# Loading x by 32 indirect transfers from GpSimd in place of eight plain ones from SyncE

**Trace summary.** One profiled execution on the slowest core, in us unless ns is written; L12 is line 12 of the kernel. 1 busy time (PEld: TensorE's weight loads), 2 busy tenths in 40 slices (PEclk: granted clock), 3 DMA queues, 4 the chain that ended last, 5 costly groups with the idle time before them and its releaser, 6 DMA issues. The chain is left out here.

```text
span 1337.7 us, 17180 instructions
## 1 busy us (share of the span) xinstructions
PE 1158.8 (87%) x5107; PEld 873.1 (65%) x5107; DVE 1007.9 (75%) x1655; ACT 734.9 (55%) x976; POOL 338.9 (25%) x365
## 2 busy tenths in 40 slices
PE   3378836999999999965799999999987799999998
PEld 2145425888888888843466666666656688888886
DVE  7579956899899989987556556655662489999997
ACT  2369966887887888842133343343342455555553
POOL 2000003555555555532011111111121111111110
PEclk9679967999999999976599999999997899999999
DMA  3010010000000000000000000000004000000000
GB/s 81 5 60 0 0 46 18 0 1 0 0 0 0 0 0 0 0 6 1 0 1 1 1 1 0 0 0 0 0 1 117 1 0 9 8 8 8 8 8 16
DMA packets 26903, 13.56 MB, mean 10 GB/s; under 512 B 8696, under 2 KB 25840, under 8 KB 26864
## 3 DMA queue, kind: packets, MB, share of 16 engines
q1 hardware_dynamic: 26864, 13.08, 3.5%
HBM read 10.98 MB, written 2.10 MB: 10 GB/s over the span
## 5 line engine op out<-in xcount | busy, mean ns | idle before, releaser
L995 POOL PARTITION_BROADCAST e_gb<-e_rows x192 | 260.6, 1359 | 557.4 <-DVE e_hg L920 214.4
L916 DVE TENSOR_TENSOR hg<-hg,e_gb 128x1024 f32<-128x1024 f32 x128 | 170.9, 1336 | 40.1 <-ACT hg L873 24.6
L873 ACT ACTIVATE hg<-e_p_up,b1T 128x512 f32<-128x512 f32 x256 | 162.5, 687 | 69.6 <-PE e_p_up L73 67.7
L934 DVE TENSOR_TENSOR e_g_lo<-hg,e_g_hi 128x1024 fp32r<-128x1024 f32 x128 | 156.1, 1220 | 4.3 <-ACT e_g_hi L883 2.5
L1364 PE MATMUL p_o<-ex,va 128*128 128x512 f32 (+3 forms) x512 | 152.0, 440 | 1.6 <-ACT ob_den L1453 1.5
L873 ACT ACTIVATE e_hg<-e_p_up,bT 128x512 f32<-128x512 f32 x128 | 81.2, 686 | 125.1 <-PE e_p_up L73 113.1
L1444 ACT ACTIVATE ex<-p_st 128x1280 f32<-128x1280 f32 x64 | 79.3, 1238 | 120.4 <-PE p_st L1354 119.7
L883 ACT ACTIVATE e_g_hi<-hg 128x1024 fp32r<-128x1024 f32 x128 | 135.7, 1060 | 3.9 <-DVE hg L916 3.9
L1525 DVE TENSOR_REDUCE mxs<-p_s 128x1 f32<-128x128 f32 x240 | 101.0, 484 | 46.4 <-PE p_s L1319 46.3
L1364 PEld LDWEIGHTS p_o<-ex,va 128*128 128x128 f32 x512 | 94.3, 192 | 55.2 <-issue 33.7
L1276 POOL TENSOR_SCALAR_AFFINE_SELECT ex<-ex 128x384 f32<-128x384 f32 x64 | 34.2, 535 | 336.0 <-ACT ex L1444 336.0
(11 more groups left out here) (333 smaller groups left out, 2469.5 us busy)
## 6 DMA issues: line engine op xcount, KB each, us to landing
xres<-in_L_attn_x_dram SPq DMA_DIRECT2D x8, 256.0 KB, 5.0
hg<-in_L_ffn_w_dram SPq DMA_DIRECT2D x1, 2048.0 KB, 8.4
w_raw<-in_L_ffn_w_dram SPq DMA_DIRECT2D x4, 512.0 KB, 6.0
out_dram<-xres SPq DMA_DIRECT2D x8, 256.0 KB, 2.3
wr<-in_L_ffn_W_dram SPq DMA_DIRECT2D x1, 1024.0 KB, 5.5
az<-in_L_ffn_A_dram SPq DMA_DIRECT2D x12, 32.0 KB, 3.6
wg_raw<-in_L_attn_W_g_dram SPq DMA_DIRECT2D x1, 288.0 KB, 3.4
br<-in_L_ffn_B_dram SPq DMA_DIRECT2D x2, 128.0 KB, 5.8
```

Of the source, the lines that this page charges most:

```text
L873: last = nc.scalar.activation(h[:, e % 2, c, :], p_up[:, e % B, c, :], act_fn, bias=bias_up[:, e, c:c + 1])
L916: nc.vector.tensor_tensor(g[:, e % 2, :, :], h[:, e % 2, :, :], gb[:, e % 2, :].unsqueeze(1).broadcast_to([P, 2, T]), ALU.mult).then_inc(s ...
L934: nc.vector.tensor_tensor(g_lo[:, e % BUFS, :, :], g[:, e % 2, :, :], raw(g_hi[:, e % BUFS, :, :]), ALU.subtract).then_inc(s_lo, 1)
L995: pool.partition_broadcast(gb[:, e % 2, :], rows_in[row:row + 1, (e // ROWS) % 2, :], channels=P).then_inc(s_gb, 1)
```

**Old kernel.**

| What | Value |
|---|---|
| Measured time, median of two | 1334.1 us |
| Time of the profiled execution (its span) | 1337.7 us |
| TensorE busy | 1158.8 us (87%) |
| VectorE busy | 1007.9 us (75%) |
| ScalarE busy | 734.9 us (55%) |
| GpSimd busy | 338.9 us (25%) |
| DMA, all queues | 13.56 MB in 26903 packets, mean 10 GB/s |

**Reference program.**

```python
x = L0_attn_x                                  # (8, 512, 128) float32
xn = _layernorm(x, axis=-1)
x = x + _L0_attn_ref(xn, ...) + _L0_ffn_ref(xn, ...)   # linear scan mixer; 16 experts, top 4
xn = _layernorm(x, axis=-1)
x = x + _L1_attn_ref(xn, ...) + _L1_ffn_ref(xn, ...)   # causal attention; 8 experts, top 2
return x
```

**Patch.** The eight transfers of SyncE go. GpSimd numbers the rows with an `iota` into a tile `token` (element p, k holds 128k + p), zeroes the second half of `xres`, waits for both, and issues 32 indirect transfers, each of which fetches 128 rows of 512 bytes by the numbers in one column of `token`. The transfers of blocks 16 to 31 add what they fetch to the zeroed tile. All this stands ahead of GpSimd's other work in this stage. The semaphores are the same four, with eight blocks each; each now counts eight transfers, not two.

```diff
+        token = sb("token", [P, NB], I32)
+        s_token = sem("tokens_numbered")
...
                     @block.sync
                     def _(sp):
-                        if x_loads:
-                            for n in range(N):
-                                sp.dma_start(xres[:, n * J:(n + 1) * J, :],
-                                             x_in[n].rearrange("(j p) d -> p j d", p=P)).then_inc(s_xload[n // 2], 16)
                         sp.wait_ge(s_rwz, 1)
...
                     @block.gpsimd
                     def _(pool):
+                        if x_loads:
+                            pool.iota(token[:], pattern=[[P, NB]], base=0, channel_multiplier=1).then_inc(s_token, 1)
+                            pool.memset(xres[:, NB // 2:NB, :], 0.0).then_inc(s_token, 1)
+                            pool.wait_ge(s_token, 2)
+                            for k in range(NB):
+                                gathered = bass.IndirectOffsetOnAxis(token[:, k:k + 1].bitcast(mybir.dt.uint32), 0)
+                                rows = x_in.rearrange("n t d -> (n t) d")
+                                if k < NB // 2:
+                                    pool.indirect_dma_start(xres[:, k, :], None, rows,
+                                                            gathered).then_inc(s_xload[k // (2 * J)], 16)
+                                else:
+                                    pool.indirect_dma_start(xres[:, k, :], None, rows, gathered,
+                                                            compute_op=ALU.add).then_inc(s_xload[k // (2 * J)], 16)
                         pool.memset(r.c2[:], 0.0).then_inc(r.s_c2z, 1)
                         aside["gpsimd"](pool)
...
                                 if k % (2 * J) == 0:
-                                    dve.wait_ge(s_xload[k // (2 * J)], 2 * 16)
+                                    dve.wait_ge(s_xload[k // (2 * J)], 2 * J * 16)
```

**Outcome.** The kernel now needs 4.5% more time.

| | Time | Against before |
|---|---|---|
| before | 1334.1 us (2 runs) | |
| after | 1394.63 us (1393.26 and 1396.0) | 1.0451, interval 1.0425 to 1.0477; +60.5 us |

The first of these two runs is the profiled one: its span is 1391.3 us, 2.0 us under its time.

What follows compares the result with a forecast made beforehand. The prediction took the first 20 us to be bound by x; start at 12.9 us, 35 us of issues and 2.3 us landing made x 38 us later, so 1334.1 + 38 = 1372 us, range 1352 to 1396.

Steps and rivals of the forecast that it cites:

- The place of the change: First 20 us: all statistics precede the first normalisation and TensorE is otherwise idle, so later x delays the end nearly fully.
- The start: GpSimd before its first transfer: iota pays the 9.97 us first-instruction idle, then a 1.75 us fill; transfers start about 12.9 us.
- The price of an issue: GpSimd's 32 indirect issues: 1.1 us each, 35 us in all, between bounds of 0.73 and 1.36 us (23 to 44 us).
- the accumulation should hide behind the issuing: Adding transfers: no extra time expected, since transfers are issued slower than the DMA engines moved x before.
- an issue cost over 1.7 us: GpSimd's indirect issues: a price above this was named as one way for the time to go above the range.
- The last statistics: VectorE after the last transfer lands at 50.3 us: statistics end at about 50.6 us, 38 us later than before.
- Later stages unchanged: Everything after x: the 38 us lateness was added to 1334.1 us, with no term for a change in later stages.

**Why the direction was right and the size too small.**

**The main cause.** The kernel became 60.5 us slower (1334.1 to 1394.6 us, ratio 1.0451, interval 1.0425 to 1.0477). About 51 us of it are the lateness of x: GpSimd hands over 32 indirect transfers one after another, 16 that do not add every 1.25 us and 16 adding ones every 1.84 us, and everything later waits for the last block. The last statistics end at 63.2 us, before it was 12.6 us. The rest, some 9 us, comes nearly all from the 128 bytes per partition of the tile of row numbers, allocated ahead of the router's, the mixer's and the experts' tiles, which it moves. With that tile alone, unused, the kernel before took 1343.96 us against 1336.19 us, 7.8 us more. With the whole change but the tile allocated last it took 1387.3 us, 51.1 us over the kernel before on the same chip, which is the lateness of x and no more.

**The place of the change, right.** The forecast said that all of x must be there before the first normalisation and that TensorE has nothing else to do, so lateness counts nearly in full. With all 32 indirect transfers plain, that is without adding, x was 38.9 us late and the time 47.2 us longer; with half of x fetched by such plain ones and the rest loaded by SyncE, 22.5 and 32.8 us. The difference is about the same fixed part each time, 8 to 10 us. One microsecond of the lateness is given back on the way: VectorE's `a_rstd`, behind the statistics, lasted 1.35 us before and ended with GpSimd's fill of `gT` (16.12 and 16.08 us), and 0.18 us after the change, where that fill was already done. So the first normalisation is 49.7 us late and the experts' first matmul 49.6 us (256.7 against 207.1 us).

**The start, right in kind and a little too long.** The forecast read an idle stretch of 9.97 us ahead of GpSimd's affine_select as a cost of its first instruction beyond the fills, which iota would pay instead. It did: iota stood behind 7.42 us of idle time, and the affine_select, 53 us later, behind 0.16 us. The first transfer began at 10.15 us, forecast 12.9. With eight direct transfers issued by GpSimd and no iota, the stretch (9.31 us) stood ahead of the affine_select again, so a direct transfer does not pay it.

**The price of an issue, too low for the adding half.** This is the term that was mis-sized. The forecast took 1.1 us for every indirect transfer, adding or not, 35 us in all, between SyncE's 0.73 us for a plain issue and GpSimd's 1.36 us for a broadcast. Measured: 16 x 1.25 + 16 x 1.84 = 49.4 us. The plain half is 2.4 us over the forecast, the adding half 11.8 us. The sentence "the accumulation should hide behind the issuing" had the wrong picture: it looked at the DMA engines, which had time enough (while the adding transfers are issued, from 30.5 to 59.8 us, their mean busy share is 0.29), but adding holds the issuer itself, 1.54 us in place of 0.94. Replacing the adding transfers by plain ones and dropping the fill of half of `xres` brought x 11.7 us forward and the time down to 1381.28 us, with the transfers at 0.94 to 0.96 us each, the first alone at 1.30. By the profile's packets an adding transfer of 128 rows is 144 packets, a plain one 32. That more packets mean more work for GpSimd fits these two, but packets alone do not set the price: a direct transfer of 256 KB from GpSimd is 80 packets and takes it 0.78 us, less than the 32 packets of an indirect one. Why adding takes longer stays open. The forecast also said that the time would pass its range if an issue cost over 1.7 us; by its own sum that needs 1.84 us on average, and the average was 1.54.

**The last statistics, too short.** The forecast gave 0.3 us between the landing of the last transfer and the end of its statistics, enough for one block. VectorE waits for eight blocks at a time, and the statistics of the last eight took 1.65 us.

**GpSimd's rows end before the data are there.** They end after 0.94 or 1.54 us, while landing takes a median of 2.9 us from the issue. This agrees with the Trainium skill, page "Perfetto Trace Analysis", section "DMA Instruction — SWDGE (GPSIMD)", by which the end of such an instruction in the profile is the end of writing descriptors and not of moving data. The Trainium skill, page "DMA: Bandwidth & Descriptors", section "Anatomy of one DMA — SWDGE (gpsimd) path", calls the time for making descriptors small and variable, with many of them made before their cost shows. That fits the direct transfers here (0.78 us of GpSimd for 256 KB) and not the indirect ones (0.94 us for 64 KB, 1.54 us with adding, plus 0.30 us between); for them the measurement decides.

**Later stages unchanged, wrong.** The forecast carried the lateness of x to the end as if nothing else could differ, and did not look at the new tile in the diff, by which the change reaches far beyond the first 20 us. Both experts' stages grew by 3 to 4 us each. In the stretch where TensorE is the limit and the granted clock is full, it did 872 matmuls in 200 us in place of 880. The kernel before with only the unused tile shows it, and the whole change with the tile allocated last does not (both stages as long as before, 387.5 and 288.5 us, and 880 matmuls again).

**The sum.** Start -2.8, issues +14.2, landing and statistics of the last eight +1.2 give 50.6 us for x in place of 38; with the 7.8 us that the tile cost by itself that is 58.4 us, measured 60.5. The forecast of 1372 us with a range up to 1396 held the time only at its upper end, and that it did is in part luck: the issues were forecast 14 us too short, and the tile's cost was no term of the sum at all.

**What stays open.** Which of the moved tiles matters, by how many bytes, and by what mechanism TensorE loses 0.9%. Only one shift, 128 bytes, was tried. `x_hi`, `x_lo`, `gT` and the identity lie ahead of the new tile and did not move, so their own place is not the cause; their distance to the moved tiles is not ruled out. VectorE's product was faster in the shifted layout (1312 ns against 1376) while TensorE got slower, so it isn't that product that held TensorE up. The last microsecond or two of each sum lies within the spread of the runs.

**What to carry to other kernels.**

Count indirect transfers by the number of issues: on the path to the first use of the data each one here (128 rows, 64 KB) costs GpSimd over a microsecond, and one that adds half as much again, so ask whether the rows are contiguous and one direct transfer would do. A transfer that adds is paid for by its issuer even where the DMA engines are idle most of the time. Where a diff adds a small tile ahead of others, tight matmul stages behind it can change in length (here by about 1%, for the worse), so test the tile alone, or allocate it last, before crediting the difference to the idea.

**What the runs showed of the hardware.**

- An unused 128 bytes per partition, allocated behind the first eight tiles and ahead of the rest, cost 7.8 us of 1336 (ratio 1.0057, interval 1.004 to 1.0075); TensorE, busy all the time at the full granted clock, did 0.9% fewer matmuls.
- GpSimd is held 0.94 us by an indirect transfer of 128 rows of 512 bytes, 1.54 us if it adds, and 0.78 us by a direct transfer of 256 KB; 0.30 us pass between two indirect ones. The packets are 32, 144 and 80.
- GpSimd's first iota or affine_select stood behind 7.2 to 10.0 us of idle time that no releaser explains (7.2 to 7.7 us in the four programs where it was iota, 9.0 to 10.0 us in the four where it was affine_select), once in each program; fills and direct transfers didn't.
- In the five traces in which VectorE's `a_rstd` began during GpSimd's fill of `gT`, it ended 0.04 us behind that fill (after up to 3.03 us); in the three in which it began later it took 0.18 to 0.34 us.
